# An attention kernel on eight cores: GpSimd's 1024-column additions and multiplications as pairs of 512-column instructions

## The chip, the cores and the metric

The kernel runs on the 8 cores of one Trainium2 chip, two dies of four cores each. Every core works on one image of the batch and none talks to another. The time is the device time of the slowest core, in microseconds (us). Engines are named as the profile names them: PE is TensorE (PEld its weight loads), DVE is VectorE, ACT is ScalarE, POOL is GpSimd, SP is SyncE, which here issues all DMAs.

## The reference

```python
# x: (8, 32, 32, 768); one image is N = 1024 tokens of C = 768 channels; 12 heads of 64
...
qkv = jnp.einsum('bnc,cd->bnd', x.reshape(B, N, C), qkv_w) + qkv_b   # x is group-normed first
...
q = _apply_rope_cat(q, rope)          # t * cos + _rot_half(t) * sin
k = _apply_rope_cat(k, rope)
attn = jnp.einsum('bhqd,bhkd->bhqk', q * SCALE, k)
attn = jax.nn.softmax(attn, axis=-1)
out = jnp.einsum('bhqk,bhkd->bhqd', attn, v)
...
return jnp.einsum('bhwc,cd->bhwd', out, proj_w) + proj_b             # and x is added again
```

## The kernel before

Each core handles its 12 heads as 6 pairs. A pair is 4 units (two heads, and for each head two halves of 512 queries), a unit is 8 tiles of 128 keys by 512 queries, so a pair has 32 tiles, counted by `i`. float32 precision is kept by splitting operands into a high and a low part, each of which TensorE multiplies on its own. While the 32 tiles of pair `p` go through, the projections of pair `p + 1` go through beside them. Which projection, split or sum stands at which `i` is written out by hand in tables (`X_PLAN`, `Y_PLAN`, `ROPE`, `ROPE_ADD`, `RECIPROCALS`, `NORMALISE`, `ATT_SPLIT`); each engine has its own stream in program order, and semaphores tie the streams together.

For one tile the chain is: TensorE makes scores `st` (L1041, L1042); ScalarE takes the exponential twice, rounded into `p_hi` (L594) and in full over `st` (L595); VectorE makes the low part `p_lo` (`p_low`, L791); TensorE multiplies both with the values (L1054, L1060). At the end of a unit ScalarE copies part of the result (`unit_out`, L650, L653) and VectorE adds the rest (`unit_sum`, L824, L826), and only then may TensorE begin the next unit's accumulation in the same banks.

GpSimd does this beside it:

- `add_up` sums the eight tiles of `p_hi` of a unit two at a time. Three instructions of 1024 columns fill `acc` (L512 for the first, L515 for the other two) and a fourth of 512 columns folds it into `acc_sum` (L522). Each waits on `acc_done` for the one ahead of it. ScalarE may overwrite tile `k` of `p_hi` in the next unit only when `acc_done` says that the addition which reads it is over: tiles 0 to 3 wait for the first addition, 4 and 5 for the second, 6 and 7 for the third.
- `split_sum` (L527) makes the low part of that sum, 512 columns.
- `rope` (L498, L499) multiplies a half of q or k with cosines and sines, four instructions of 512 columns for q and four for k in each pair.
- `normalise` (L536) multiplies a head's output by the reciprocals, 64 partitions by 1024 columns.
- In the last pair it splits the projection weights (L554, 768 columns).

VectorE instructions that read both inputs from SBUF play a part below: the rope additions (`rope_add`, L797, two of 512 columns for q at `i` = 10 and 11, two in a row for k at `i` = 19), the low parts of q and k (`qk_lo`, L801, 1024 columns), the low part of the weights (L780, 768 columns), and in the last pair the low parts of the attention output (`att_low`, L843, 512 columns). `p_low`, the maxima and `unit_sum` read at least one input from PSUM. The rope addition of k is followed on ScalarE by the rounding of k (L619), and the next exponentials stand behind that on ScalarE; `qk_lo` of k comes on VectorE right after the rounding, ahead of the next `p_low`.

Of the kernel before, what the change touches and what calls it, by code (L numbers as in the profile page):

```python
# [19 lines left out]
Q = 512  # L20
# [3 lines left out]
UNITS = 2 * HALVES  # L24
# [150 lines left out]
def build(nc, xT, wqkv, bqkv, ropeT, wp, bp, out):  # L175
    fp32, f32r = mybir.dt.float32, mybir.dt.float32r
    ALU, ACT, AX = mybir.AluOpType, mybir.ActivationFunctionType, mybir.AxisListType
# [10 lines left out]
    with ExitStack() as ctx:  # L188
        def sb(name, shape, dt=fp32):
            return ctx.enter_context(nc.sbuf_tensor(name, shape, dt))  # L190
# [4 lines left out]
        def sem(name):  # L195
            return ctx.enter_context(nc.semaphore(name))
# [20 lines left out]
        p_hi, p_lo = sb("p_hi", [P, KT, Q], f32r), sb("p_lo", [P, KT // 2, Q], f32r)  # L217
        acc, acc_sum, sum_hi = sb("acc", [P, 2, Q]), sb("acc_sum", [P, Q]), sb("sum_hi", [P, Q], f32r)
        sum_lo = sb("sum_lo", [P, Q], f32r)

        t1_both, recip_b = sb("t1", [P, 2, Q]), sb("recip_b", [P, N])
# [6 lines left out]
        att = sb("att", [P, PAIRS, N])  # L228
# [40 lines left out]
        def y_bank(job):  # L269

            return Y_AT[job] % 2, Y_AT[job] // 2
# [35 lines left out]
        acc_done, fold_done = sem("acc_done"), sem("fold_done")  # L307
# [4 lines left out]
        att_done = sem("att_done")  # L312
# [9 lines left out]
        def sum_chain(unit):  # L322


            half = unit % HALVES
            if unit >= (PAIRS * 2 - 1) * HALVES:
                return PAIRS * 2 - 1, slice(0, D), slice(0, Q)
            return unit // HALVES, slice(0, P), slice(0, N)
# [147 lines left out]
        def _(pool):  # L476
            g = nc.gpsimd
# [23 lines left out]
            def add_up(p, i):  # L501

                unit, r = p * UNITS + i // KT, i % KT // 2
                if r == 0:
                    return

                pool.wait_ge(hi_done, p * TILES + i + 2)
                if r == 1:
                    if unit:

                        pool.wait_ge(fold_done, unit)
                    g.tensor_tensor(acc[:], p_hi[:, 0:2], p_hi[:, 2:4], ALU.add).then_inc(acc_done, 1)  # L512
                else:
                    pool.wait_ge(acc_done, unit * 3 + r - 1)
                    g.tensor_tensor(acc[:], acc[:], p_hi[:, 2 * r:2 * r + 2], ALU.add).then_inc(acc_done, 1)  # L515
                if r == 3:
                    pool.wait_ge(acc_done, unit * 3 + 3)
                    if unit:

                        bank, n_before = y_bank(("sum", unit - 1))  # L520
                        pool.wait_ge(y_done[bank], n_before + 1)
                    g.tensor_tensor(acc_sum[:], acc[:, 0], acc[:, 1], ALU.add).then_inc(fold_done, 1)  # L522
# [6 lines left out]
            def normalise(unit):  # L529
                n, _, cut = sum_chain(unit)  # L530
                part = slice(unit // 2 % 2 * D, unit // 2 % 2 * D + D)

                pool.wait_ge(rb_load, n * 16 + 16)
                pool.wait_ge(u_free, unit + 1)
                out_att = att[part, unit // UNITS, cut]
                g.tensor_tensor(out_att, out_att, recip_b[part, cut], ALU.mult).then_inc(att_done, 1)  # L536
                if part.start:

                    pool.wait_ge(att_done, n + 1)
# [4 lines left out]
            for p in range(PAIRS):  # L544
                e, nxt = p + 1, p < LAST
                for i in range(TILES):
                    if i % KT == 1 and p * UNITS + i // KT:
                        split_sum(p * UNITS + i // KT - 1)
                    if i % 2 and i + 1 < TILES and p * UNITS + (i + 1) // KT < LAST_UNIT:
                        add_up(p, i + 1)  # L550
                    if p == LAST:
                        for t in WP_SPLIT.get(i, ()):
                            pool.wait_ge(wphi_done, t + 1)
                            g.tensor_tensor(xn_lo[:, t * C:t * C + C], wp_raw[t % len(wp_raw)], xn_hi[:, t * C:t * C + C],  # L554
                                            ALU.subtract).then_inc(wplo_done, 1)
                    if nxt:
                        for job in ROPE.get(i, ()):
                            rope(e, *job)
                    if i in NORMALISE and p * UNITS + NORMALISE[i] > 0:
                        if NORMALISE[i] < 0:  # L560

                            pool.wait_ge(fold_done, p * UNITS + 3)
                        normalise(p * UNITS + NORMALISE[i])
            normalise(LAST_UNIT - 1)

            pool.wait_ge(atthi_done, 2 * LAST + 1)
# [662 lines left out]
```

## Time and profile before

| | us |
|---|---|
| Median of 3 runs (lowest, highest) | 548.13 (545.14, 548.31) |
| Profiled execution | 552.62 |
| Span of its slowest core, core 7 | 550.9 |
| Spans of the eight cores | 538.5 to 550.9 |
| Busy on core 7: PE, DVE, ACT, POOL | 507.4, 421.6, 349.5, 339.3 |

The span is what the trace of a core covers; 1.7 us of the execution lie outside it. The trace is that of core 7 unless another core is named. The granted clock is the share of full speed at which TensorE ran; it has two levels, 1.2 and 2.4 GHz, so a stretch with 0.86 was partly at the lower one.

### The profile page before, as it was taken

Reading aid. Unit: us, or ns where it says so; the run is one execution under the profiler, and the core shown is the slowest. Engines: PE = TensorE matmul, PEld = TensorE weight load, DVE = VectorE, ACT = ScalarE, POOL = GpSimd, SP = SyncE. Lnnn points to the kernel's source line nnn. Section 1 sums busy time; section 2 is a strip of 40 time slices with the busy share of each in tenths; the row PEclk is TensorE's granted clock in tenths of the full one; section 3 lists DMA queues with packets and bytes.
Section 4 is the critical chain, followed back from the end, with each engine's and each line's share of the span. In section 5 each row is a group of like instructions: output and inputs, shape, how many; then the busy total and the mean of one; then the engine's idle time right before and its main releaser. Section 6 shows DMA issues by size and latency. Waiting matters only on the chain.

```text
span 550.9 us, 6935 instructions; the slowest of 8 cores (538.5 to 550.9 us)
## 1 busy us (share of the span) xinstructions
PE 507.4 (92%) x2086; PEld 372.3 (68%) x2086; DVE 421.6 (77%) x627; ACT 349.5 (63%) x606; POOL 339.3 (62%) x185
## 2 busy tenths in 40 slices
PE   0499999899999989999999999899999979999997
PEld 0387567665687756787666877567877646777775
DVE  5674749798877967788877779877888689865666
ACT  0533447678687567769757876787697686554630
POOL 1100039777759877669886588886699986726510
PEclk9999889899999989999999999999999967999999
DMA  8626511231621432422506115324225373300006
GB/s 212 179 71 168 140 52 29 66 66 43 145 62 46 103 78 45 100 67 78 125 20 145 53 35 125 64 58 101 67 57 123 128 173 109 121 21 2 20 11 228
DMA packets 24228, 48.71 MB, mean 88 GB/s; under 512 B 9344, under 2 KB 9344, under 8 KB 24192
## 3 DMA queue, kind: packets, MB, share of 16 engines
q1 hardware_dynamic: 24192, 48.28, 34.4%
q8 instruction: 17, 0.28, 0.2%
q14 instruction: 19, 0.16, 0.1%
HBM read 19.80 MB, written 3.19 MB: 42 GB/s over the span
## 4 chain that ended last, share of the span: by engine, by line
PE 65%; DVE 14%; issue 7%; ACT 6%; DMA 3%; POOL 2%; SPq 1%; ACTq 0%; DVEq 0%; POOLq 0%
PE bx L979 16%; PE by L1083 8%; PE u L1060 6%; PE bx L997 6%; PE u L1054 6%; PE st L1041 6%; PE st L1042 6%; PE st L979 4%; DVE maxes L812 3%; DVE p_lo L791 3%; DVE raw_k L797 3%; DMA att<-xT 2%; PE by L1089 2%; ACT st L595 2%; PE st L997 2%
## 5 line engine op out<-in xcount | busy, mean ns | idle before, releaser
L594 ACT ACTIVATE p_hi<-st 128x512 fp32r<-128x512 f32 x192 | 114.9, 599 | 99.4 <-PE st L1042 97.5
L812 DVE TENSOR_REDUCE maxes<-by 128x1 f32<-128x512 f32 x192 | 125.1, 683 | 43.5 <-PE by L1083 43.0
L791 DVE TENSOR_TENSOR p_lo<-st,p_hi 128x512 fp32r<-128x512 f32 x192 | 130.3, 682 | 20.8 <-ACT st L595 20.0
L515 POOL TENSOR_TENSOR acc<-acc,p_hi 128x1024 f32<-128x1024 f32 x46 | 118.0, 2565 | 36.8 <-ACT p_hi L594 32.4
L595 ACT ACTIVATE st<-st 128x512 f32<-128x512 f32 x192 | 114.6, 597 | 0.0
L512 POOL TENSOR_TENSOR acc<-p_hi 128x1024 f32<-128x1024 f32 x23 | 59.1, 2568 | 51.8 <-ACT p_hi L594 51.8
L1060 PE MATMUL u<-p_lo,vs 128*128 128x512 f32 x192 | 79.5, 414 | 7.8 <-DVE p_lo L791 6.4
L1054 PE MATMUL u<-p_hi,vs 128*128 128x512 f32 x192 | 80.6, 420 | 1.4 <-issue 1.2
L1041 PE MATMUL st<-qa,ka 128*128 128x512 f32 x192 | 77.6, 404 | 2.5 <-ACT qb L632 2.5
L1042 PE MATMUL st<-qb,kb 65*128 65x512 f32 x192 | 77.8, 405 | 0.0
L979 PE MATMUL bx<-xn_hi,w_hi 128*128 128x512 f32 x174 | 72.9, 419 | 0.0
L979 PE MATMUL bx<-xn_lo,w_hi 128*128 128x512 f32 x174 | 71.2, 409 | 0.0
L979 PE MATMUL bx<-xn_hi,w_lo 128*128 128x512 f32 x174 | 70.5, 405 | 0.0
L527 POOL TENSOR_TENSOR sum_lo<-acc_sum,sum_hi 128x512 fp32r<-128x512 f32 x23 | 30.5, 1324 | 39.4 <-ACT sum_hi L660 39.3
L1060 PEld LDWEIGHTS u<-p_lo,vs 128*128 128x128 f32 x192 | 37.4, 195 | 21.6 <-DVE p_lo L791 11.8
L1054 PEld LDWEIGHTS u<-p_hi,vs 128*128 128x128 f32 x192 | 37.0, 193 | 14.4 <-issue 8.2
L1041 PEld LDWEIGHTS st<-qa,ka 128*128 128x128 f32 x192 | 37.0, 193 | 12.1 <-issue 4.6
L979 PEld LDWEIGHTS bx<-xn_hi,w_hi 128*128 128x128 f32 x174 | 33.7, 194 | 14.4 <-issue 7.0
L1042 PEld LDWEIGHTS st<-qb,kb 65*128 65x128 f32 x192 | 37.1, 193 | 8.5
L1083 PE MATMUL by<-k_hi,q_hi 64*128 64x512 f32 x96 | 38.9, 476 | 2.3 <-DVE maxes L812 2.2
L979 PEld LDWEIGHTS bx<-xn_lo,w_hi 128*128 128x128 f32 x174 | 34.0, 196 | 9.6 <-issue 3.3
L979 PEld LDWEIGHTS bx<-xn_hi,w_lo 128*128 128x128 f32 x174 | 34.2, 196 | 9.0 <-issue 1.5
(209 smaller groups left out, 826.9 us busy)
## 6 DMA issues: line engine op xcount, KB each, us to landing
w_raw<-wqkv SPq DMA_DIRECT2D x16, 384.0 KB, 3.7
ka<-k_hi SPq DMA_DIRECT2D x24, 256.0 KB, 4.6
att<-xT SPq DMA_DIRECT2D x6, 512.0 KB, 10.1
rot<-raw_q SPq DMA_DIRECT2D x48, 64.0 KB, 2.0
qa<-q_hi SPq DMA_DIRECT2D x12, 256.0 KB, 3.0
qb<-q_hi SPq DMA_DIRECT2D x12, 256.0 KB, 3.7
qa<-raw_q SPq DMA_DIRECT2D x12, 256.0 KB, 4.3
kb<-raw_k SPq DMA_DIRECT2D x12, 256.0 KB, 4.4
```

The lines of the kernel that those rows point to most:

```text
L512: g.tensor_tensor(acc[:], p_hi[:, 0:2], p_hi[:, 2:4], ALU.add).then_inc(acc_done, 1)
L515: g.tensor_tensor(acc[:], acc[:], p_hi[:, 2 * r:2 * r + 2], ALU.add).then_inc(acc_done, 1)
L594: a.activation(p_hi[:, k], st[:, n % ST], ACT.Exp, scale=SCALE).then_inc(hi_done, 1)
L595: a.activation(st[:, n % ST], st[:, n % ST], ACT.Exp, scale=SCALE).then_inc(exp_done, 1)
L791: v.tensor_tensor(p_lo[:, n % (KT // 2)], st[:, n % ST], p_hi[:, i % KT], ALU.subtract).then_inc(lo_done, 1)
L812: v.tensor_reduce(maxes[:, i // 2, i % 2:i % 2 + 1], by[:, bank], AX.X, ALU.max, negate=True).then_inc(y_free[bank], 1)
L979: return t_.matmul(bank, wt[:, t * P:t * P + P], xt[:, t * N + half * Q:t * N + half * Q + Q], start=i == 0, stop=i == PROD - 1)
L1041: t_.matmul(st[:, n % ST], ka[h][:, key], qa[h][:, qs], start=True, stop=False)
L1042: t_.matmul(st[:, n % ST], kb[h][0:D + 1, key], qb[h][0:D + 1, qs], start=False, stop=True).then_inc(st_done, 1)
L1054: t_.matmul(u1[:], vs[h][:, k, 0:2 * D], p_hi[:, k], start=k == 0, stop=k == KT - 1)
L1060: t_.matmul(u2[:], vs[h][:, k, D:3 * D], p_lo[:, n % (KT // 2)], start=k == 0, stop=k == KT - 1).then_inc(pv_done, 1)
L1083: m = t_.matmul(by[:, bank], queries[:, qt * P:qt * P + P], keys[:, kh * Q:kh * Q + Q], start=True, stop=True)
```

## The change

Each of GpSimd's 1024-column additions and multiplications is issued as two instructions of 512 columns. The semaphore is raised by the second alone, and the second has no wait of its own. The one `normalise` of the last unit chain that was 512 columns wide stays one instruction.

```diff
                     if unit:
 
                         pool.wait_ge(fold_done, unit)
-                    g.tensor_tensor(acc[:], p_hi[:, 0:2], p_hi[:, 2:4], ALU.add).then_inc(acc_done, 1)
+                    for j in range(2):
+                        m = g.tensor_tensor(acc[:, j], p_hi[:, j], p_hi[:, 2 + j], ALU.add)
+                    m.then_inc(acc_done, 1)
                 else:
                     pool.wait_ge(acc_done, unit * 3 + r - 1)
-                    g.tensor_tensor(acc[:], acc[:], p_hi[:, 2 * r:2 * r + 2], ALU.add).then_inc(acc_done, 1)
+                    for j in range(2):
+                        m = g.tensor_tensor(acc[:, j], acc[:, j], p_hi[:, 2 * r + j], ALU.add)
+                    m.then_inc(acc_done, 1)
...
-                out_att = att[part, unit // UNITS, cut]
-                g.tensor_tensor(out_att, out_att, recip_b[part, cut], ALU.mult).then_inc(att_done, 1)
+                for j in range(cut.stop // Q):
+                    cols_j = slice(j * Q, j * Q + Q)
+                    out_att = att[part, unit // UNITS, cols_j]
+                    m = g.tensor_tensor(out_att, out_att, recip_b[part, cols_j], ALU.mult)
+                m.then_inc(att_done, 1)
```

GpSimd's stream in pair 1, from the rope products of k on, before: the names left of the arrow are written, those right of it read, and the bracket holds the semaphores waited for.

```order
76 L498 TENSOR_TENSOR raw_k<-raw_k,cos2 128x512 [waits rot_k0_load]
77 L499 TENSOR_TENSOR rot<-rot,sin2 128x512
78 L498 TENSOR_TENSOR raw_k<-raw_k,cos2 128x512 [waits rot_k1_load]
79 L499 TENSOR_TENSOR rot<-rot,sin2 128x512
80 L527 TENSOR_TENSOR sum_lo<-acc_sum,sum_hi 128x512 [waits sumhi_done]
81 L512 TENSOR_TENSOR acc<-p_hi 128x1024 [waits fold_done,hi_done]
82 L515 TENSOR_TENSOR acc<-acc,p_hi 128x1024 [waits acc_done,hi_done] x2
83 L522 TENSOR_TENSOR acc_sum<-acc 128x512 [waits y_done1,acc_done]
```

The same place in the changed kernel, whose lines are numbered differently from L512 on:

```order
121 L498 TENSOR_TENSOR raw_k<-raw_k,cos2 128x512 [waits rot_k1_load]
122 L499 TENSOR_TENSOR rot<-rot,sin2 128x512
123 L531 TENSOR_TENSOR sum_lo<-acc_sum,sum_hi 128x512 [waits sumhi_done]
124 L513 TENSOR_TENSOR acc<-p_hi 128x512 [waits fold_done,hi_done]
125 L513 TENSOR_TENSOR acc<-p_hi 128x512
126 L518 TENSOR_TENSOR acc<-acc,p_hi 128x512 [waits acc_done,hi_done]
127 L518 TENSOR_TENSOR acc<-acc,p_hi 128x512
128 L518 TENSOR_TENSOR acc<-acc,p_hi 128x512 [waits acc_done,hi_done]
129 L518 TENSOR_TENSOR acc<-acc,p_hi 128x512
130 L526 TENSOR_TENSOR acc_sum<-acc 128x512 [waits y_done1,acc_done]
```

Nothing has moved past anything else: each addition stands as a pair, and the second of a pair waits for no semaphore.

GpSimd's stream at the start of the last pair, before:

```order
144 L527 TENSOR_TENSOR sum_lo<-acc_sum,sum_hi 128x512 [waits sumhi_done]
145 L512 TENSOR_TENSOR acc<-p_hi 128x1024 [waits fold_done,hi_done]
146 L554 TENSOR_TENSOR xn_lo<-sin2,xn_hi 128x768 [waits wphi_done]
147 L554 TENSOR_TENSOR xn_lo<-cos2,xn_hi 128x768 [waits wphi_done]
148 L515 TENSOR_TENSOR acc<-acc,p_hi 128x1024 [waits acc_done,hi_done] x2
```

And there in the changed kernel:

```order
233 L531 TENSOR_TENSOR sum_lo<-acc_sum,sum_hi 128x512 [waits sumhi_done]
234 L513 TENSOR_TENSOR acc<-p_hi 128x512 [waits fold_done,hi_done]
235 L513 TENSOR_TENSOR acc<-p_hi 128x512
236 L561 TENSOR_TENSOR xn_lo<-sin2,xn_hi 128x768 [waits wphi_done]
237 L561 TENSOR_TENSOR xn_lo<-cos2,xn_hi 128x768 [waits wphi_done]
238 L518 TENSOR_TENSOR acc<-acc,p_hi 128x512 [waits acc_done,hi_done]
239 L518 TENSOR_TENSOR acc<-acc,p_hi 128x512
```

The 768-column splits of the weights between them stay whole. The streams of the other engines are the same in both kernels.

## Rows read from the trace of the kernel before

**Rows 1.** Cores view: span in us and mean granted TensorE clock.

```profile
core 0: 539.0 us, clock 0.987
core 7: 550.9 us, clock 0.968
```

**Rows 2.** Source views of core 7: count, shortest/median/longest in ns, first and last start.

```profile
L515 POOL TENSOR_TENSOR acc<-acc,p_hi x46: 2357/2402/3177, 78.1 to 506.1; 128x1024 f32<-128x1024 f32 x46
L522 POOL TENSOR_TENSOR acc_sum<-acc x23: 1280/1296/1897, 86.0 to 510.8; 128x512 f32<-128x512 f32 x23
L797 DVE TENSOR_TENSOR raw_k<-raw_k,rot x10: 677/1779/2884, 116.6 to 416.9; 128x512 f32<-128x512 f32 x10
L801 DVE TENSOR_TENSOR raw_k<-raw_k,k_hi x6: 1218/2213/2236, 58.1 to 419.8; 128x1024 fp32r<-128x1024 f32 x6
```

**Rows 3.** Timeline, pair 0: start, duration (us), engine, line; brackets: idle before, releaser.

```profile
94.61 2.39 POOL L512 TENSOR_TENSOR acc<-p_hi 128x1024 f32<-128x1024 f32 x1
95.25 2.30 DVE L797 TENSOR_TENSOR raw_q<-raw_q,rot 128x512 f32<-128x512 f32 x1
...
99.09 0.87 PE L1089 MATMUL by<-ident_r,neg_m 128*128 128x128 f32 x4 [1.68 <-DVE neg_m L819]
```

**Rows 4.** Timeline, pair 1, rope products of k and q's low part.

```profile
181.41 1.95 DVE L801 TENSOR_TENSOR raw_q<-raw_q,q_hi 128x1024 fp32r<-128x1024 f32 x1
...
182.24 2.27 POOL L499 TENSOR_TENSOR rot<-rot,sin 128x512 f32<-128x512 f32 x1
```

**Rows 5.** Timeline, pair 1, from the rope addition of k to the stalls of PE.

```profile
187.67 4.63 DVE L797 TENSOR_TENSOR raw_k<-raw_k,rot 128x512 f32<-128x512 f32 x2
188.90 2.85 POOL L512 TENSOR_TENSOR acc<-p_hi 128x1024 f32<-128x1024 f32 x1
...
192.96 0.50 PE L1060 MATMUL u<-p_lo,vs 128*128 128x512 f32 x1 [0.54 <-DVE p_lo L791]
...
193.42 2.21 DVE L801 TENSOR_TENSOR raw_k<-raw_k,k_hi 128x1024 fp32r<-128x1024 f32 x1 [0.52 <-ACT k_hi L619]
...
196.29 0.50 PE L1060 MATMUL u<-p_lo,vs 128*128 128x512 f32 x1 [1.66 <-DVE p_lo L791]
```

**Rows 6.** The same place on core 0, up to the next unit's first tile.

```profile
182.58 2.38 DVE L797 TENSOR_TENSOR raw_k<-raw_k,rot 128x512 f32<-128x512 f32 x2
...
184.37 2.85 POOL L512 TENSOR_TENSOR acc<-p_hi 128x1024 f32<-128x1024 f32 x1
...
187.65 0.60 ACT L594 ACTIVATE p_hi<-st 128x512 fp32r<-128x512 f32 x1
...
191.69 0.68 DVE L826 TENSOR_TENSOR att<-u,t 64x512 f32<-64x512 f32 x1
...
193.60 0.39 PE L1060 MATMUL u<-p_lo,vs 128*128 128x512 f32 x1
```

**Rows 7.** Windows view: us, then busy us (count) by engine, granted clock, DMA share, GB/s.

```profile
100.00:110.00 10.00, 9.66 (x35) 7.31 (x35) 6.95 (x12) 7.77 (x14) 7.43 (x6) 0.86 0.32 73
190.00:200.00 10.00, 7.79 (x28) 5.30 (x27) 8.62 (x9) 7.54 (x13) 9.56 (x5) 0.92 0.37 79
200.00:210.00 10.00, 10.00 (x35) 6.38 (x34) 6.53 (x13) 4.56 (x9) 6.34 (x4) 0.91 0.09 29
450.00:460.00 10.00, 8.29 (x20) 5.29 (x20) 9.83 (x10) 7.14 (x14) 9.62 (x5) 0.50 0.31 85
```

**Rows 8.** Timeline of DVE at the start of the last pair.

```profile
450.98 2.86 DVE L843 TENSOR_TENSOR w_lo<-att,xn_hi 128x512 fp32r<-128x512 f32 x1
...
457.56 2.62 DVE L843 TENSOR_TENSOR w_lo<-att,xn_hi 128x512 fp32r<-128x512 f32 x1
...
461.30 3.49 DVE L843 TENSOR_TENSOR q_hi<-att,xn_lo 128x512 fp32r<-128x512 f32 x2
```

**Rows 9.** Timeline near the end: VectorE's last split of this kind, and PE's wait.

```profile
520.47 3.49 DVE L843 TENSOR_TENSOR ka<-att,qa 128x512 fp32r<-128x512 f32 x2
...
525.27 0.50 PE L997 MATMUL bx<-xn_hi 128*128 128x512 f32 x1 [0.30 <-DVE rot L851]
```

## The prediction

> **What bounds the kernel now.** I read the cores view first [rows 1]: the eight cores run the same program and differ by 12 us, and the longer a core takes, the lower its mean clock. On core 7 TensorE is busy 507.4 of 550.9 us, so it sets the end, and only two things can be won: its idle gaps, and the stretches in which it runs at the lower clock. Then I looked for what ends each gap longer than 0.25 us. After the start nearly all of them end with VectorE: `p_low`, the maxima, or the reduction behind them. So the question is what makes VectorE late, and here the durations tell [rows 2]. A rope addition L797 takes 0.68 us at its shortest and 1.78 in the middle of the list; `qk_lo` L801 takes 1.22 at its shortest and 2.21 in the middle. The same instruction on the same sizes takes one or two us more where GpSimd is at work.
>
> Pair 0 shows how [rows 3]. GpSimd's L512 runs from 94.61 to 97.00. L797 starts at 95.25 and ends at 97.55, which is 0.55 after the end of L512: it stood still until GpSimd's instruction was over, then ran at its usual speed. It works the other way too [rows 4]: GpSimd's L499 takes 2.27 instead of 1.28 while it lets L801 finish. So two VectorE inputs in SBUF and a GpSimd instruction exclude each other, for a whole instruction. The same rows show that VectorE gets in between two GpSimd instructions that follow each other with no semaphore between them. TensorE pays for the wait in pair 0 with a gap of 1.68 us [rows 3]; all eight cores have it.
>
> **What the change costs GpSimd.** 69 additions and 11 products, 80 instructions, become 160. One 1024-column instruction takes 2.40 us in the middle, two of 512 columns 2 x 1.28 to 2 x 1.30 [rows 2], so each adds at most 0.2 us, and all of them 16 us on an engine with 339.3 of 550.9 busy. Who waits for GpSimd? The high part of the sum on ScalarE, and the exponentials behind `acc_done`. No wait on GpSimd stands among TensorE's gaps, and a unit gets only 3 x 0.2 = 0.6 us later. I take nothing for it; without the cover it would be the slower rival below.
>
> **What it gives, place by place on core 7.** Where VectorE meets GpSimd it will wait for at most 1.28 us instead of 2.4.
>
> Pair 0: the first half of L512 ends at 94.61 + 1.28 = 95.89, so L797 ends near 96.6 instead of 97.55: 1.0 us, straight out of the gap of 1.68.
>
> Late pairs, 1 and 3 on core 7 [rows 5]: the two L797 for k together take 4.63 us where 2 x 0.68 would do. The first waits for the 512-column low sum ahead of it, which stays; the second waits for the whole of L512, and that falls from 2.4 to 1.28, a gain of 1.1. The rounding of k on ScalarE follows and then L801, 1.2 us after `p_low` resumes. GpSimd's next instruction starts at the same moment as that `p_low`, so a 1024-column one is then half through (L801 takes 2.21 instead of 1.22, a wait of 1.0), a 512-column one is just over (a wait of about 0.1). That is another 0.9. VectorE's next `p_low` comes 2.0 us earlier and TensorE's two gaps there are 0.54 and 1.66 [rows 5]. I take 1.9 for each of the two pairs, 3.8.
>
> Early pairs, 2 and 4 on core 7, all four on core 0: there the first L797 starts ahead of the low sum, and the pair takes 2.38 [rows 6], both waits behind 512-column instructions. Nothing changes until L801. It will come as the first half of L512 ends, take the port between the halves, and save 0.9; but then the second half, and with it `acc_done`, comes 1.2 + 0.2 later. ScalarE's L594 at 187.65 needs that. L512 starts to run at about 184.8 there and ends at 187.2; it would end at 184.8 + 1.28 + 1.2 + 1.28 = 188.6, and L594 would start 0.9 later. Behind it ScalarE and VectorE are back to back up to `unit_sum`, L826, which ends at 192.37; TensorE needs it at 193.60, 1.2 later [rows 6]. So the 0.9 fits in the 1.2, and what is gained is only a small gap: I take 0.2 a pair, 0.4. If instead the second half gets the port first, L801 waits 1.28 instead of 1.0, a loss of 0.3 a pair.
>
> Last pair [rows 7, 8]: between 450 and 460 VectorE is busy 9.83 of 10 us and TensorE 8.29 at the lower clock, so VectorE sets the pace. Three L843 wait 2.2, 1.9 and 2.2 us. The first wait falls by 1.1 (behind L512). The second does not gain on top of it: arriving 1.1 earlier, that L843 meets the 768-column weight split, which stays whole, and then its neighbour has to wait for the next half. The third falls by 1.1, but it only makes up for the half more that now stands between. I take 1.0 in all; the bounds are 0.5 and 3.3 (1.1 for each).
>
> End [rows 9]: the two L843 at 520.47 lose 1.1 of their wait, but TensorE's gap behind them is 0.30. I take 0.3; the bounds are 0 and 1.1.
>
> Sum on core 7: 1.0 + 3.8 + 0.4 + 1.0 + 0.3 = 6.5 us.
>
> **The clock.** After the gap of pair 0 the granted clock is 0.86 in 100 to 110, which costs 0.14 x 10 = 1.4 us; after the gaps of pair 1 it is 0.92 and then 0.91, which costs 0.8 + 0.9 = 1.7 [rows 7]. Each fall follows a gap of over 1.6 us on a busy engine, and cores 0, 1 and 5 have the gap of pair 0 without the fall, so it is a matter of chance that a smaller gap makes rarer. I take both back on core 7, 3.1 us. The long stretch at the lower clock at the start of the last pair begins with waits on DMAs; I leave it.
>
> Profiled execution: 552.6 - 6.5 - 3.1 = 543.0. That execution lies 4.5 above the median, with two late pairs on its slowest core; most other cores have one or none. For the median I take one late pair: 1.0 + 1.9 + 3 x 0.2 + 1.0 + 0.3 = 4.8, and one fall of the clock, 1.6: 548.1 - 6.4 = 541.7. I forecast **542.3**, between the two. All else being equal a measurement of this kernel can tell 1%, 5.5 us, from no change.
>
> **Rivals.**
>
> Gaps close in part. The slowest core decides, late pairs are a matter of chance (whether L797 or the low sum comes first is decided within some hundredths of a us), and another core may fall to the lower clock somewhere else. Then only pair 0, the last pair and the end are left: 1.0 + 1.0 + 0.3 = 2.3, and the time is 548.1 - 2.3 = 545.8. For it speaks the variety among the cores [rows 1].
>
> The halves act as one. If GpSimd held the port through two instructions that no semaphore parts, VectorE would wait as now. Against it stands L801 between L498 and L499 [rows 4]. The time would be 548.1 plus up to 1 for GpSimd's longer additions, 549. The Trainium skill, "GPSIMD Engine Reference", section 2.1, says that each of GpSimd's eight cores starts the next instruction when its own share of the last is done, and that nothing else holds them together; read so, a second half without a wait could keep the port from ever coming free. By that rule VectorE would have waited for both L498 and L499; the trace does not agree.
>
> The exponentials wait for GpSimd, and the kernel becomes slower. This is the delay of L594 by 0.9 in the early pairs, at the first exponential of the next unit in pairs 1 to 4. It decides if TensorE's 1.2 us of room at L826 [rows 6] is used up, as it is where TensorE itself comes 0.9 earlier. Then each of four pairs loses up to 0.9, and with a fall of the clock each 1.7 more: 4 x 2.6 = 10.4, against the 2.3 that are sure: 548.1 + 8.1 = 556.
>
> That the change does not do what it says can be left out: the order of instructions shows all 80 as pairs.
>
> **How the numbers follow.** Forecast, 539 to 544: 0.50. Gaps close in part, 544 to 547.5: 0.28. Halves as one, 547.5 to 550: 0.08. Exponentials wait, 550 to 558: 0.08. More than forecast (the upper bounds of the last pair and the end, 2.3 and 0.8 more), 536 to 539: 0.06. The range 537 to 549.5 leaves out about 0.12 and takes in the bounds. Under 542.65 lie some three quarters of the forecast's case (0.38) and all of the last one: faster by over 1% 0.44, within 1% 0.49, slower by over 1% (above 553.6) 0.07.
>
> **What would show each step.** GpSimd: 265 instead of 185 instructions, halves of 1.28 to 1.30 us, 350 to 356 us busy. VectorE: the middle duration of L797 for k falls from 1.78 to about 1.3, no single one takes more than 2.1, and L801 for k falls from 2.21 to about 1.3. TensorE: the gap of pair 0 falls from 1.68 to 0.7 on every core, and the gaps of 1.66 are gone. I am wrong if L801 for k still takes 2.2 or more, if ScalarE's L594 shows waits for GpSimd's addition, or if the gaps close and the clock falls as often as before.

## The result, and the profile after

| | before | changed |
|---|---|---|
| Median, us (lowest, highest) | 547.52 (545.14, 548.31), 4 runs | 541.27 (540.85, 542.06), 4 runs |
| Ratio to before, 95% interval | | 0.9895 [0.986, 0.9929] |
| Profiled execution, us | 552.62 | 542.06 |
| Spans of the eight cores, us | 538.5 to 550.9 | 533.6 to 540.3 |

The kernel became faster by 1.05%; a second comparison, below, gave 540.57. The forecast was 542.3. Every time in this document is the median of all runs of a kernel, but every ratio compares the means of the fast runs alone (in some executions the cores of one die show a lower granted clock and take longer), so a ratio need not be the quotient of two medians. In the cores view the slowest core is now core 0, and core 7, the slowest before [rows 1], is 15 us shorter; columns as there.

```profile
core 0: 540.3 us, clock 0.980
...
core 7: 535.7 us, clock 0.986
```

The source views of core 0 answer to [rows 2] (count, shortest/median/longest in ns).

```profile
L518 POOL TENSOR_TENSOR acc<-acc,p_hi x92: 1267/1292/2172, 77.9 to 496.4; 128x512 f32<-128x512 f32 x92
...
L804 DVE TENSOR_TENSOR raw_k<-raw_k,rot x10: 679/1726/1779, 113.5 to 406.9; 128x512 f32<-128x512 f32 x10
...
L808 DVE TENSOR_TENSOR raw_k<-raw_k,k_hi x6: 1216/1792/2375, 58.0 to 409.8; 128x1024 fp32r<-128x1024 f32 x6
```

A half takes 1.29 us, as expected. The longest rope addition of k fell from 2.88 to 1.78 us, since it no longer waits for a 1024-column instruction; the middle one fell only from 1.78 to 1.73, where 1.3 was expected. And the low part of k (L808) still reaches 2.37 us, more than before, with 1.79 in the middle instead of the expected 1.3: one of the prediction's own signs of being wrong.

Pair 0 in the timeline of core 0 answers to [rows 3]: L804 is let in after the first half and takes 1.25 instead of 2.30 us, and TensorE's gap ahead of L1096 is 0.63 us instead of 1.68. All eight cores have 0.56 to 0.63 here.

```profile
94.19 3.00 POOL L513 TENSOR_TENSOR acc<-p_hi 128x512 f32<-128x512 f32 x2
94.80 1.25 DVE L804 TENSOR_TENSOR raw_q<-raw_q,rot 128x512 f32<-128x512 f32 x1
...
97.59 0.63 PE L1096 MATMUL by<-ident_r,neg_m 128*128 128x128 f32 x4 [0.63 <-DVE neg_m L826]
```

The early pair of core 0 answers to [rows 6]. L808 starts at 188.13, when the first half of L513 is ending, and takes 2.37 us: the second half went first.

```profile
184.64 2.38 DVE L804 TENSOR_TENSOR raw_k<-raw_k,rot 128x512 f32<-128x512 f32 x2
...
186.43 2.99 POOL L513 TENSOR_TENSOR acc<-p_hi 128x512 f32<-128x512 f32 x2
...
188.13 2.37 DVE L808 TENSOR_TENSOR raw_k<-raw_k,k_hi 128x1024 fp32r<-128x1024 f32 x1 [0.52 <-ACT k_hi L626]
...
191.16 0.50 PE L1067 MATMUL u<-p_lo,vs 128*128 128x512 f32 x1 [0.39 <-DVE p_lo L798]
```

In pair 2 TensorE's gap at this place is longer: 1.40 us on core 0 where it was 0.92 before, and 0.69 to 1.40 on the eight cores where it was 0.31 to 1.26.

```profile
265.98 0.50 PE L1067 MATMUL u<-p_lo,vs 128*128 128x512 f32 x1 [1.40 <-DVE p_lo L798]
```

A late pair (the first L804 starts after the low sum) answers to [rows 5]; of the 32 pairs 1 to 4 on the eight cores only one is late, pair 3 of core 0. The two L804 take 3.33 us instead of 4.63, and L808 finds the port free, 1.23 instead of 2.21. TensorE has no gap over 0.3 us there.

```profile
332.70 1.28 POOL L531 TENSOR_TENSOR sum_lo<-acc_sum,sum_hi 128x512 fp32r<-128x512 f32 x1
332.90 3.33 DVE L804 TENSOR_TENSOR raw_k<-raw_k,rot 128x512 f32<-128x512 f32 x2
333.94 3.46 POOL L513 TENSOR_TENSOR acc<-p_hi 128x512 f32<-128x512 f32 x2
...
337.35 1.23 DVE L808 TENSOR_TENSOR raw_k<-raw_k,k_hi 128x1024 fp32r<-128x1024 f32 x1 [0.52 <-ACT k_hi L626]
```

Windows of core 7 answer to [rows 7]: the granted clock is at full speed at both places (after the us: busy time by engine, clock, DMA share, GB/s).

```profile
100.00:110.00 10.00, 9.47 (x40) 6.61 (x39) 9.56 (x16) 8.01 (x16) 10.00 (x8) 1.00 0.45 102
190.00:200.00 10.00, 10.00 (x38) 6.31 (x37) 7.92 (x15) 6.00 (x12) 9.62 (x9) 1.00 0.12 29
```

On cores 0, 1 and 5 another fall remains, near 64 us, before any addition of GpSimd; it costs 3.0 us, makes these cores the slowest, and is found on some cores of most kernels below. The windows of core 0:

```profile
60.00:70.00 10.00, 9.14 (x33) 5.95 (x34) 6.51 (x11) 4.94 (x9) 0.00 (x0) 0.76 0.65 166
70.00:80.00 10.00, 10.00 (x35) 6.37 (x33) 5.83 (x10) 3.90 (x7) 4.61 (x4) 0.90 0.13 32
```

The last of these waits, near the end on core 0 [rows 9], 2.38 us for the two where it was 3.49:

```profile
509.53 2.38 DVE L850 TENSOR_TENSOR ka<-att,qa 128x512 fp32r<-128x512 f32 x2
```

To compare kernels by stage I took, on every core, the time from the first exponential of a pair to that of the next. Median of the eight cores and, in brackets, shortest and longest, in us:

```
kernel            pair 0            pair 1            pair 2            pair 3            pair 4  last, first half  second half
before            69.9 (68.5-73.0)  74.3 (73.1-77.1)  73.7 (73.4-75.8)  74.0 (73.3-77.7)  73.2    46.3 (46.2-46.7)  41.2
changed           66.9 (66.8-70.0)  73.6 (73.6-73.7)  74.4 (73.9-74.8)  73.1 (72.9-73.3)  73.6    45.3 (45.2-46.0)  40.6
additions alone   68.4 (66.8-69.9)  73.6 (73.5-73.7)  74.1 (73.8-74.9)  73.2 (73.1-73.3)  73.6    45.3 (45.2-46.8)  41.2
products alone    68.6 (68.3-73.0)  73.2 (73.1-77.1)  73.7 (73.4-76.2)  73.8 (73.3-77.4)  73.2    46.3              40.6
first add. alone  70.8 (67.7-70.9)  73.5 (73.2-73.6)  74.2 (73.9-74.6)  74.0 (73.4-74.3)  73.4    47.0 (46.4-47.3)  41.2
weights too       66.9              73.6 (73.6-73.7)  74.4 (74.1-75.0)  73.2 (73.1-73.8)  73.6    47.1 (45.6-47.2)  40.6
no additions      65.8 (64.3-67.4)  72.3 (72.2-72.7)  73.0 (72.7-73.1)  72.3 (72.2-72.7)  72.2    42.1 (41.8-42.9)  41.2
wait, first add.  67.0 (67.0-70.1)  73.5 (73.4-73.8)  74.2 (73.7-74.9)  72.9 (72.9-73.2)  73.4    45.3 (45.2-46.8)  40.6
wait, all adds    67.1 (67.1-70.2)  72.9 (72.9-73.3)  73.7 (73.4-74.1)  73.1 (72.9-73.3)  72.9    45.3 (45.3-46.8)  40.7
quarters          66.1 (66.0-67.4)  73.2 (73.1-73.2)  73.8 (73.6-74.0)  73.8 (73.7-74.0)  73.2    53.0 (52.7-53.1)  40.6
q., halves last   67.7 (66.1-69.2)  73.1 (73.1-73.2)  73.9 (73.4-74.1)  73.6 (73.3-73.8)  73.1    52.2 (52.1-52.2)  40.6
... and a pause   66.1 (66.1-69.2)  73.2 (73.1-73.2)  73.8 (73.6-74.0)  73.9 (73.6-74.1)  73.2    47.4 (45.9-48.7)  40.6
q., with waits    67.1 (67.0-73.3)  74.4 (74.4-75.3)  74.4              74.9 (74.4-75.2)  74.4    46.6 (46.6-48.1)  40.6
```

The shortest value of pair 0 is the one without any fall of the clock.

### The profile page after: what moved, and what is told of

Its sections match the earlier page's. It is cut to its first block, busy times and chain, and to the rows that moved or that the text cites. A ratio compares the mean times of both kernels' runs of the same rounds, so it can differ in the third digit from the quotient of the medians.

```text
span 540.3 us, 7015 instructions; the slowest of 8 cores (533.6 to 540.3 us)
## 1 busy us (share of the span) xinstructions
PE 500.4 (93%) x2086; PEld 368.8 (68%) x2086; DVE 417.0 (77%) x627; ACT 349.1 (65%) x606; POOL 355.6 (66%) x265
## 4 chain that ended last, share of the span: by engine, by line
PE 64%; DVE 14%; issue 7%; ACT 4%; POOL 4%; DMA 4%; SPq 1%; ACTq 0%; DVEq 0%; POOLq 0%
PE bx L986 15%; PE by L1090 7%; PE bx L1004 6%; PE u L1067 6%; PE u L1061 6%; PE st L1048 6%; PE st L1049 5%; PE st L986 4%; DVE maxes L819 4%; DVE p_lo L798 3%; DVE raw_k L804 2%; DMA att<-xT 2%; PE by L1096 2%; PE st L1004 2%; PE u L986 2%
## 5 line engine op out<-in xcount | busy, mean ns | idle before, releaser
L518 POOL TENSOR_TENSOR acc<-acc,p_hi 128x512 f32<-128x512 f32 x92 | 127.5, 1406 | 25.5 <-ACT p_hi L601 20.3
L513 POOL TENSOR_TENSOR acc<-p_hi 128x512 f32<-128x512 f32 x46 | 63.6, 1400 | 51.8 <-ACT p_hi L601 51.8
L986 PE MATMUL bx<-xn_hi,w_hi 128*128 128x512 f32 x174 | 71.3, 410 | 0.0
L986 PE MATMUL bx<-xn_lo,w_hi 128*128 128x512 f32 x174 | 69.9, 402 | 0.0
L986 PE MATMUL bx<-xn_hi,w_lo 128*128 128x512 f32 x174 | 69.4, 399 | 0.0
```

The lines of the kernel that those rows point to most:

```text
L513: m = g.tensor_tensor(acc[:, j], p_hi[:, j], p_hi[:, 2 + j], ALU.add)
L518: m = g.tensor_tensor(acc[:, j], acc[:, j], p_hi[:, 2 * r + j], ALU.add)
L986: return t_.matmul(bank, wt[:, t * P:t * P + P], xt[:, t * N + half * Q:t * N + half * Q + Q], start=i == 0, stop=i == PROD - 1)
```

## The experiments

**The changed kernel again, beside the others.** No edit.

> The changed kernel once more, for a second profile and a tighter ratio. If the late pairs (both rope additions of k taking over 4 us) are a matter of chance, one or two of the 32 pairs 1 to 4 on the eight cores should be late here; if the shorter instructions rule them out, none. Time: 541.3 as before, and the ratio to the kernel before between 0.986 and 0.993.

540.57 us, ratio 0.991 [0.9872, 0.9947]. One of the 32 pairs is late again (pair 1 of core 1), so late pairs are not ruled out.

**Additions alone, products alone.** One puts back the line of `normalise`, the other the two of `add_up`.

```diff
+                out_att = att[part, unit // UNITS, cut]
+                g.tensor_tensor(out_att, out_att, recip_b[part, cut], ALU.mult).then_inc(att_done, 1)
```

> Only the 69 additions are halved, the 11 products stay whole. Port theory (VectorE's two-input instructions wait for the whole GpSimd instruction in progress): pair 0, pairs 1 to 4 and the first half of the last pair are as in the changed kernel, only the two splits of the attention output near the end wait for a whole product again, which costs 0.3 to 0.6 us: 541.8. Rival (it is the products, which sit ahead of the last pair): no gain, 547.5.

> Only the 11 products are halved. Port theory: VectorE meets a product only near the end, where 0.6 us can be won: 546.9, not to be told from the kernel before. Rival as above: 541.3.

Additions alone: 542.78, ratio 0.9921 [0.9877, 0.9965]. Products alone: 548.59, ratio 1.0037 [1.0, 1.0073]. The intervals of additions alone and of the changed kernel overlap; the table separates them: pair 0, the late pairs and the first half of the last pair belong to the additions, the 0.6 us of the second half to the products. With products alone the stages of over 77 us are still there. With additions alone three of 32 pairs are late and none takes over 74.9.

**The first addition alone**, the one that VectorE meets in [rows 3, 5]; L518 and the products are whole again.

> The kernel before with only the first addition of each unit halved (23 of 80). The wait of pair 0, the second rope addition in late pairs and the first of three waits in the last pair stand behind this one. So pair 0 is as short as in the changed kernel (66.9 and not 68.5), no pair is late by more than 1.3, the end keeps its 41.2. Time 542.5. If instead the other two additions carry the gain: 546 or more.

545.57, ratio 0.9988 [0.9955, 1.0022]: a miss. Pair 0 gains 0.8 us (67.7 against 68.5), not the 1.6 of the change. The first half of the last pair, 46.4 at best, gains nothing. So half of the gain in pair 0 and all of it in the last pair come only when the accumulating additions, which the prediction priced at nothing, are halved as well. No run halves those alone, so whether they bring it by themselves isn't shown.

**No additions.** What the additions cost in all. The first and the accumulating additions are cut to one column, so this kernel leaves out most of the softmax sums; the edit of the accumulating ones:

```diff
+                    w_ = slice(0, 1)
+                    g.tensor_tensor(acc[:, 0:1, w_], acc[:, 0:1, w_], p_hi[:, 2 * r:2 * r + 1, w_], ALU.add).then_inc(acc_done, 1)
```

> GpSimd's additions are cut to one column (the softmax sums are therefore not those of the reference), all semaphores and the other instructions stay. It is the ceiling of what shorter additions can bring. Port theory: VectorE's waits behind additions are all gone (2.2 and 1.9 us in the last pair, 1.0 at the low part of k in pairs 1 to 4, 1.7 in pair 0), so it must be faster than the changed kernel, by 2 to 5 us: 536 to 539. Rival (the gain of the change comes from fewer falls of the clock and not from shorter waits): no faster than 541.

530.89, ratio 0.9713 [0.9672, 0.9755], more than expected. Against the changed kernel each of pairs 1 to 4 is 0.8 to 1.4 us shorter, pair 0 2.5 (shortest with shortest) and the first half of the last pair 3.2: some 10 us still hung on the additions in the changed kernel. How much of it is VectorE's waiting for the port, and how much the waits of other engines for the sums, isn't separated.

**A wait between the halves of the first addition.** The second half waits for the first; the arithmetic stays.

```diff
-                    for j in range(2):
-                        m = g.tensor_tensor(acc[:, j], p_hi[:, j], p_hi[:, 2 + j], ALU.add)
-                    m.then_inc(acc_done, 1)
+                    g.tensor_tensor(acc[:, 0], p_hi[:, 0], p_hi[:, 2], ALU.add).then_inc(half_done, 1)
+                    pool.wait_ge(half_done, unit + 1)
+                    g.tensor_tensor(acc[:, 1], p_hi[:, 1], p_hi[:, 3], ALU.add).then_inc(acc_done, 1)
```

> The changed kernel, and in the first addition of each unit the second half waits on a semaphore for the first. In the trace of the changed kernel L808 (low part of k) arrives just as the first half ends and still takes 2.37 us: the second half has the port first. If that race is decided by the missing pause, the pause of 0.14 us that a semaphore brings gives the port to L808: it takes 1.3 instead of 2.37 in the early pairs, the second half ends 1.1 later and the exponential L601 behind acc_done starts 0.9 later. By the prediction's reckoning TensorE has 1.2 us of room for that, so pairs 1 to 4 get 0.2 to 0.4 us shorter each (73.2 instead of 73.6): 540. Rival: the exponentials' delay reaches TensorE and the pairs get up to 0.9 longer: 543 to 544.

539.47, ratio 0.9889 [0.9843, 0.9935]. The time overlaps with the changed kernel's, and pairs 1 to 4 are only 0.1 to 0.2 us shorter in the median, where 0.2 to 0.4 was expected. The source view of core 0 is clear: no L808 for k waits any more, and none does on the other seven cores.

```profile
L808 DVE TENSOR_TENSOR raw_k<-raw_k,k_hi x6: 1217/1226/1226, 58.1 to 406.4; 128x1024 fp32r<-128x1024 f32 x6
```

**The weight splits as halves too** (two of 384 columns in place of 768).

> The changed kernel with GpSimd's 768-column splits of the projection weights also as two instructions, of 384 columns. The prediction said that the whole 768-column splits eat half of the gain in the last pair. Then its first 16 tiles get 0.3 to 1.0 us shorter (45.3 to about 44.7) and all else stays: 540.6. Rival (the wait there is decided by the additions alone): 45.3 stays, 541.3.

541.21, ratio 0.9912 [0.988, 0.9943]: no gain beside the changed kernel. The first half of the last pair is 45.6 on three cores and 47.1 to 47.2 on five. These five have a second stretch at the lower clock; on core 4 the windows give 0.83 in 450 to 460, where core 7 of the changed kernel has 1.00. Without it the splits still bring nothing (45.6 against 45.3), so that they eat half of the gain there, as the prediction had it, isn't borne out.

**Quarters.** Additions and products in pieces of 256 columns.

```diff
+                    for j in range(4):
+                        c_ = slice(j % 2 * (Q // 2), j % 2 * (Q // 2) + Q // 2)
+                        m = g.tensor_tensor(acc[:, j // 2, c_], acc[:, j // 2, c_], p_hi[:, 2 * r + j // 2, c_], ALU.add)
```

> The same 80 operations as four instructions of 256 columns each. Port theory: a wait is at most 0.7 instead of 1.28 us, so pair 0 gets 0.5 shorter, the first half of the last pair 0.5 to 1.5, the low part of k waits 0.5 less in each of four pairs; against it GpSimd gets some 80 x 0.3 = 24 us busier, and acc_done comes 0.3 later each time. Sum 2 to 3 us faster than the changed kernel: 539. Rival (GpSimd's fixed cost per instruction and its delays take over): slower than the changed kernel, 543 or more.

547.13, ratio 1.0004 [0.9977, 1.0031]: the expected 539 was a miss. Pairs 0, 1, 2 and 4 are a little shorter than with halves, pair 3 is a little longer, in 30 of the 40 pairs 0 to 4 an exponential waits 1.0 us for GpSimd's addition, and the first half of the last pair is 7.7 us longer in the median (52.7 to 53.1 on the eight cores). Its timeline on core 0:

```profile
433.29 1.82 POOL L563 TENSOR_TENSOR xn_lo<-rot,xn_hi 128x768 fp32r<-128x768 f32 x1
...
434.99 10.90 DVE L852 TENSOR_TENSOR w_hi<-att,xn_hi 128x512 fp32r<-128x512 f32 x1 [0.90 <-ACT xn_hi L673]
435.08 1.27 POOL L533 TENSOR_TENSOR sum_lo<-acc_sum,sum_hi 128x512 fp32r<-128x512 f32 x1
...
436.31 2.78 POOL L514 TENSOR_TENSOR acc<-p_hi 128x256 f32<-128x256 f32 x4
...
439.06 1.80 POOL L563 TENSOR_TENSOR xn_lo<-sin,xn_hi 128x768 fp32r<-128x768 f32 x1
440.82 1.79 POOL L563 TENSOR_TENSOR xn_lo<-cos,xn_hi 128x768 fp32r<-128x768 f32 x1
442.58 2.75 POOL L520 TENSOR_TENSOR acc<-acc,p_hi 128x256 f32<-128x256 f32 x4
...
447.14 1.39 PE L1092 MATMUL by<-k_hi,q_hi 64*128 64x512 f32 x2 [9.45 <-DVE maxes L821]
```

One subtraction of 0.68 us takes 10.90. While it waits, GpSimd runs eleven instructions behind each other, none of them lengthened, and VectorE gets in when they end at 445.33 (442.58 + 2.75). TensorE stands for 9.45 us.

**Quarters, but halves in the last pair**, and **quarters with a wait between the pieces of an addition**:

```diff
+                    n_, w_ = (2, Q) if p == LAST else (4, Q // 2)
+                    for j in range(n_):
```

```diff
+                        if j:
+                            pool.wait_ge(part_done, unit * 9 + (r - 1) * 3 + j)
```

> Quarters of 256 columns for the additions of pairs 0 to 4 (and for all products), halves of 512 columns for the additions of the last pair. In the kernel with quarters everywhere the loss sat in one place: the subtraction w_hi<-att,xn_hi of the last pair took 10.8 to 10.9 us on every core, because GpSimd ran 11 instructions one right behind the other and VectorE, which had asked 34 to 122 ns before the first of them ended, got the port only when GpSimd paused. Theory A (it is that one miss, and halves there don't bring it about): the first half of the last pair is back at 45.3 us from 53.0, pairs 0 to 4 keep the quarters' 66.1, 73.1, 73.8, 73.8 and 73.1 us, which sum to 1.2 to 1.7 less than with halves: 539.5 us, no w_hi over 2 us. Theory B (quarters in earlier pairs are what shifts the last pair, through where it starts or what is queued): w_hi is again at 10 us and the time stays at 546 to 548.

> Quarters everywhere, as in the kernel that gained nothing, and each quarter of an addition waits on a semaphore for the quarter before it, so that no two of them run back to back. In the kernel with halves and such a wait in the first addition, no VectorE request lost a handover that it had come in time for; without it, requests made within some 50 ns of a handover lost it. Theory A (GpSimd instructions that are ready one behind the other keep the port from a VectorE instruction that missed the handover; a wait between them lets it in): w_hi of the last pair takes 1.5 to 2.2 us instead of 10.9, the first half of the last pair is 45.3 to 46 us instead of 53.0, and the time is 539.5 to 541.5; each wait costs GpSimd some 0.12 us, 0.35 an addition, which lies beside other work. Theory B (the number of instructions or the three-way split of the time is at fault, not their standing back to back): the last pair stays at 53 us and the time at 547 or, with the waits' cost, more.

546.62, ratio 0.998 [0.9953, 1.0006]; and 548.17, ratio 1.0024 [0.9998, 1.005]. My theory fell in the first case: with halves in the last pair the subtraction still takes 10.0 to 10.4 us. Core 5 shows that a request made too late doesn't explain it either. It comes at 434.02, 1.02 us before the instruction behind `sum_lo` starts, and loses that handover and all that follow:

```profile
432.02 1.82 POOL L565 TENSOR_TENSOR xn_lo<-rot,xn_hi 128x768 fp32r<-128x768 f32 x1
...
433.81 1.27 POOL L535 TENSOR_TENSOR sum_lo<-acc_sum,sum_hi 128x512 fp32r<-128x512 f32 x1
434.02 10.03 DVE L854 TENSOR_TENSOR w_hi<-att,xn_hi 128x512 fp32r<-128x512 f32 x1 [1.16 <-ACT xn_hi L675]
435.04 2.50 POOL L515 TENSOR_TENSOR acc<-p_hi 128x512 f32<-128x512 f32 x2
...
445.31 1.39 PE L1094 MATMUL by<-k_hi,q_hi 64*128 64x512 f32 x2 [8.84 <-DVE maxes L823]
```

In the second case the subtraction is down to 2.1 to 2.5 us and the first half of the last pair to 46.6, as theory A had it; but pairs 1, 3 and 4 take 1.1 to 1.2 us more each than with unwaited quarters, which I hadn't priced. In this kernel an exponential waits 1.0 to 1.2 us for GpSimd's addition in each of the 40 pairs 0 to 4; whether that is the whole price isn't shown. Two cores take 6 us more in pair 0 (73.0 and 73.3), each with 17 us at the lower clock from 120 us on. All this eats the gain.

**One pause.** What remained: in the quarters' kernels the subtraction meets the seventh or eighth instruction of an uninterrupted row of GpSimd (a fold, four pieces of a product, two weight splits, `sum_lo`), in the changed kernel the third, because GpSimd pauses there ahead of the first weight split. The edit, to the kernel with halves in the last pair:

```diff
-                if part.start:
-
-                    pool.wait_ge(att_done, n + 1)
+                pool.wait_ge(att_done, n + 1)
```

> The kernel with quarters in pairs 0 to 4 and halves in the last pair, with one wait more for GpSimd: after the products of each unit it waits for their own completion (before, only where the unit's rows start at 64), so that what follows doesn't stand back to back with them. In the kernel without this wait, w_hi<-att,xn_hi of the last pair came when GpSimd had run seven or eight instructions right behind each other (a fold, four products, two subtractions, sum_lo) and then took 10.0 to 10.4 us on all eight cores, even on the two cores where it came 1.0 us before the handover. In all kernels so far, of the requests of VectorE that met an uninterrupted row of GpSimd instructions at least 130 ns before a handover, nearly all of those that met the first to seventh got the port at that handover, and none of those that met the eighth or a later one. Theory A (what starves VectorE is the length of the uninterrupted row, whatever the instructions are): the wait makes w_hi meet the third instruction of a row; it takes 0.7 to 2.5 us, the first half of the last pair is 45.3 to 46.0 us instead of 52.2, pairs 0 to 4 are unchanged, and the time falls from 546.6 to 539.5 (538.5 to 541). Theory B (the place in the program or the mix of instructions is at fault, such as the quarters of the products): w_hi takes 10 us again and the time stays at 546 to 547.

541.02, ratio 0.9907 [0.9874, 0.994], against 0.998 without the wait. Timeline of core 5, where the same request came to 10.03 us:

```profile
431.89 1.82 POOL L563 TENSOR_TENSOR xn_lo<-rot,xn_hi 128x768 fp32r<-128x768 f32 x1
433.49 0.77 DVE L852 TENSOR_TENSOR w_hi<-att,xn_hi 128x512 fp32r<-128x512 f32 x1 [0.83 <-ACT xn_hi L673]
433.68 1.73 POOL L535 TENSOR_TENSOR sum_lo<-acc_sum,sum_hi 128x512 fp32r<-128x512 f32 x1
```

All eight cores have 0.69 to 1.80 us. One more semaphore wait behind the products, nothing else, takes the subtraction from 10.0 to 10.4 us down to this, and with it TensorE's gap of 8.84 us on core 5. Of the stage's 6.9 us only 4.8 come back in the median, since most cores now have a second stretch at the lower clock there (0.83 in 450 to 460 on core 5).

**A wait in every addition.** Halves, and in all three additions of a unit the second half waits for the first.

```diff
+                    g.tensor_tensor(acc[:, 0], acc[:, 0], p_hi[:, 2 * r], ALU.add).then_inc(half_done, 1)
+                    pool.wait_ge(half_done, unit * 3 + r)
+                    g.tensor_tensor(acc[:, 1], acc[:, 1], p_hi[:, 2 * r + 1], ALU.add).then_inc(acc_done, 1)
```

> Halves as in the changed kernel, and the second half of every addition (the first addition of a unit and the accumulating ones) waits on a semaphore for its first half. Theory A (the handover is what matters and the accumulating additions meet few VectorE requests): the low-part subtraction raw_k<-raw_k,k_hi is never over 2.1 us, pairs 1 to 4 as with the wait in the first addition alone, 539.5 us, within 0.5 of that kernel. Theory B (0.12 us for each wait delays the sums that exponentials and the fold wait for): 541 to 543, with stages of pairs 1 to 4 each 0.3 to 0.7 longer.

538.31 (537.63 to 538.71), ratio 0.9846 [0.9815, 0.9877]: the fastest of the kernels that compute everything. Its five runs all lie under all twelve of the changed kernel (538.96 the lowest), though the two weren't run side by side and the intervals of the ratios overlap a little; against the wait in the first addition alone, 539.47 (538.45 to 543.83), the intervals overlap. The expectation, 539.5 and pairs 1 to 4 as with that one wait, missed on the good side: pairs 1 and 4 fall from 73.5 and 73.4 to 72.9. The accumulating additions do meet requests. With the wait in the first addition alone, the low part of the weights, `w_lo` in L787, loses the handover between two accumulating halves three times on each of the eight cores: 2.1 us instead of 1.0, and a gap of TensorE of some 0.4 us ahead of the maxima. With waits in all additions no L787 takes over 1.81, and those gaps in pairs 1 and 4 are gone. The early pair on core 1:

```profile
181.40 1.75 POOL L512 TENSOR_TENSOR acc<-p_hi 128x512 f32<-128x512 f32 x1
...
183.11 1.23 DVE L808 TENSOR_TENSOR raw_k<-raw_k,k_hi 128x1024 fp32r<-128x1024 f32 x1 [0.52 <-ACT k_hi L626]
183.22 2.27 POOL L514 TENSOR_TENSOR acc<-p_hi 128x512 f32<-128x512 f32 x1
...
185.61 0.60 ACT L601 ACTIVATE p_hi<-st 128x512 fp32r<-128x512 f32 x1 [0.82 <-POOL acc L514]
```

L808 goes between the halves, and the exponential waits 0.82 us for GpSimd. TensorE has no gap over 0.3 us here. That is the early pair as the prediction described it.

## Why the prediction was right, and where it was not

The forecast of 542.3 lies 1.0 above the median. Its main mechanism holds, where VectorE meets an addition it now waits for one of 512 columns instead of 1024; one step, the early pairs, went the other way. Its terms, one by one:

- **Pair 0, -1.0.** The gap fell by 1.05 as worked out. The stage fell by 1.6 (68.5 to 66.9); with the first addition alone halved it fell by 0.8, so the rest needs the accumulating additions.
- **Late pairs, -1.9 each.** 7 of 32 before took 75.5 to 77.7 instead of 73.1 to 74.2. With halves they still occur (one of 32 here and one in its second profile, three with additions alone, five with the weight splits) but none costs more than a few tenths. The two parts came out: L808 1.23 instead of 2.21, the two L804 1.3 shorter. A late pair 1 without a fall of the clock fell from 75.5 to 73.6, which is the 1.9; the others, with a fall in most, by 2.7 to 4.6.
- **Early pairs, -0.2 each: wrong.** "It will come as the first half of L512 ends, take the port between the halves": the second half goes first, and L808 takes 2.37. The alternative that stood behind it, "a loss of 0.3 a pair", is what happened in 29 of the 32 pairs: pairs 1 and 4 are 0.4 longer than normal ones before, and pair 2 is 0.7 longer, with the gap of 1.40 us shown above. Only pair 3 is shorter, by some 0.5 in the median; a gap ahead of its maxima, 0.46 to 0.98 us on four cores before, is gone. Over the four pairs that is a loss of 1.0 us instead of the gain of 0.8. The wait between the halves turns the order round, and with waits in all additions pairs 1 and 4 gain 0.3.
- **Last pair, -1.0.** Measured 46.2 to 45.3, 0.9, and all of it from the additions. The reason given for its smallness, the whole weight splits, isn't borne out.
- **End, -0.3.** Measured 0.6, inside the bounds. It belongs to the products.
- **Clock, -1.6 in the median run.** The falls after the gaps of pair 0 and of the late pairs are gone from all eight cores. But "each fall follows a gap of over 1.6 us" was read too narrowly: on the same core 7 the clock also fell at 273 us, after a gap of 1.26, and at 65 us, after one of 0.76. The fall near 64 us stayed; it was not in the working, and in the profiled execution it now sets the end.
- **GpSimd's cost, 0.** Its busy time rose by 16.3 us to 355.6, with 265 instructions, as worked out. No exponential waited for it on six cores; on cores 2 and 6 one did, 0.81 us each, in the two early pairs in which L808 did get the port first. The slower rival's wait is thus real, and it lies within the room the prediction read from [rows 6]: with waits in all additions it stands in 22 of 32 pairs, and those are no longer for it.

So part of the closeness is luck. On a core with neither a late pair nor a fall of the clock the prediction's terms make 1.0 + 0.8 + 1.0 + 0.3 = 3.1 us, and the stages give 1.6 - 1.0 + 0.9 + 0.6 = 2.1: the error of 1.8 in the early pairs is nearly half made up for by larger terms in pair 0 and at the end. By this reckoning the other 4 us between the medians are late pairs and falls of the clock on the slowest core, for which the prediction had 1.9 + 1.6 = 3.5.

**The halves as one** did not happen at the handovers of pair 0, yet the quarters showed the thing itself, with 10.9 us for one subtraction; it was put aside too broadly because of one pair of rows. The Trainium skill, "GPSIMD Engine Reference", section 2.1, says that GpSimd's cores run on into the next instruction unless something like a wait on a semaphore holds them. Read as in the prediction, a wait is then what frees the port, and the traces agree where requests come late or rows are long (2.37 without against 1.23 us with a wait, 10.03 against 0.77 us); for requests that come early in a short row they don't. That this running on is the cause isn't shown.

## What to carry to other kernels

Where VectorE and GpSimd meet at inputs in SBUF, the wait is mostly set by the length of GpSimd's single instruction, so split it; but count what then stands back to back, since a piece that waits for nothing can go ahead of a VectorE instruction that is already there. A semaphore wait between the pieces lets VectorE in, and here it cost GpSimd about 0.1 us a piece. Splitting further (quarters here) paid a few tenths in most pairs and turned against the kernel in one place by more than it gave in all others: look at the longest instance of each VectorE instruction, not at its mean.

## What the runs showed of the hardware

**Who gets the port at a handover.** The trace shows the next GpSimd instruction starting 30 to 50 ns before the end of the one ahead. In the kernels with unwaited halves 23 to 32 requests of VectorE per kernel, on eight cores, came within 50 ns of that start and lost it, which costs 1.15 us (L808 2.37 instead of 1.22). With a wait in every addition there were two.

**Starvation.** This count goes over all fourteen traces (thirteen kernels): VectorE instructions with both inputs in SBUF that met a row of GpSimd instructions standing back to back, with no turn of VectorE in the row yet, and came at least 130 ns before a handover. Of those that met the first to the seventh, all of over 2300 got the port at that handover but 2. One of these two (core 2 with quarters, pair 0) met the seventh and then waited out its row too, 2.96 us. Two met the eighth (cores 5 and 6 of the kernel with halves in the last pair), and both lost that one and each later one. The other 14 subtractions of the two starved kernels came in the last 0.16 us of the seventh and fared alike, over up to eleven instructions. Requests that missed a handover earlier in a row lost only that one: three cores of the changed kernel, 1.83 us each. The pause that cuts the row removes the starvation. The time since the row began doesn't decide it: the starved subtractions came 7.4 to 7.8 us into their row, while in pair 0 of the changed kernel L804 comes 8.0 us into its row on every core (core 0: from 86.83, where VectorE's last turn ended, to 94.80), meets the seventh instruction, and gets the port at the next handover:

```profile
85.82 1.01 DVE L787 SCALAR_TENSOR_TENSOR w_lo<-w_raw,rstd,w_hi 128x768 fp32r<-128x768 f32 x1
85.99 2.00 POOL L526 TENSOR_TENSOR acc_sum<-acc 128x512 f32<-128x512 f32 x1
...
92.94 1.31 POOL L531 TENSOR_TENSOR sum_lo<-acc_sum,sum_hi 128x512 fp32r<-128x512 f32 x1
94.19 3.00 POOL L513 TENSOR_TENSOR acc<-p_hi 128x512 f32<-128x512 f32 x2
94.80 1.25 DVE L804 TENSOR_TENSOR raw_q<-raw_q,rot 128x512 f32<-128x512 f32 x1
```

That the count alone is the rule isn't shown; no run varied the length of the row in steps.

**The clock.** The granted clock's fall near 64 us comes before any of the changed work, on one to five of the eight cores in twelve of the fourteen traces, and not always on the same ones. What decides it stays open.
